# Hop stage of a graph kernel: slots aligned to 128 edges instead of 256, weight sums taken by ScalarE, a six-deep state ring and loads by three tiles

**Profile.** How to read it: one execution, slowest core, us unless ns; L and a number is a source line. 1 busy time by engine, 2 the same in 40 slices (tenths; PEclk the granted TensorE clock), 3 DMA queues, 4 the chain that set the end, 5 groups by cost and what they waited for, 6 DMA issues and landing times. The chain is left out here.

```text
span 7639.2 us, 121432 instructions
## 1 busy us (share of the span) xinstructions
PE 5168.5 (68%) x27793; PEld 3295.1 (43%) x27793; DVE 4178.2 (55%) x9617; ACT 2866.3 (38%) x5568; POOL 3343.5 (44%) x3809
## 2 busy tenths in 40 slices
PE   8200006775430387866886999996999996999995
PEld 4100002223420133333443766764766664766674
DVE  9300007997559998962001655554655554655554
ACT  0000004554332486840000544443545443554443
POOL 2777771111100000000000777774777774777773
PEclk9555558998665699988998999998999998999998
DMA  0000001115933121235775666666666665666665
GB/s 17 2 2 2 2 2 61 72 75 209 410 138 115 65 70 50 69 104 188 253 254 179 138 132 133 133 132 104 136 133 132 133 132 100 137 133 132 132 132 85
DMA packets 710891, 883.51 MB, mean 116 GB/s; under 512 B 127562, under 2 KB 611648, under 8 KB 691456
## 3 DMA queue, kind: packets, MB, share of 16 engines
q1 hardware_dynamic: 575632, 588.69, 28.7%
q0 software_dynamic: 129968, 291.21, 15.4%
q10 hardware_dynamic: 5184, 2.38, 0.1%
HBM read 648.43 MB, written 340.71 MB: 129 GB/s over the span
## 5 line engine op out<-in xcount | busy, mean ns | idle before, releaser
L1736 POOL DMA_INDIRECT hop_tail_rows<-nodes,hop_tail_at x2568 | 2435.0, 948 | 3005.3 <-DVE hop_tail_at L1880 2227.0
L1921 DVE TENSOR_TENSOR hop_rt<-hop_tail_rows,hop_ps_rel 128x512 f32<-128x512 f32 x642 | 441.4, 688 | 986.8 <-DMA hop_tail_rows<-nodes,hop_tail_at 948.1
L342 POOL DMA_INDIRECT slots<-sort_rec,sort_pos_i x806 | 777.8, 965 | 377.4 <-issue 245.5
L1826 ACT COPY hop_rtT<-hop_ps_rtT 128x512 f32<-128x512 f32 x642 | 376.5, 586 | 1363.2 <-PE hop_ps_rtT L1755 1358.1
L1785 PEld LDWEIGHTS hop_ps_sum<-hop_rt,hop_exT 128*128 128x128 f32 x5136 | 678.1, 192 | 320.2 <-issue 303.7
L1798 PE MATMUL hop_ps_logit<-hop_right,hop_left 128*128 128x256 f32 x2568 | 726.0, 405 | 0.0
L1778 PE MATMUL hop_ps_right<-hop_rtT,graph_kw 128*128 128x512 f32 x1284 | 718.6, 642 | 0.7 <-ACT hop_rtT L1826 0.7
L1785 PE MATMUL hop_ps_sum<-hop_rt,hop_exT 128*128 128x129 f32 x5136 | 683.8, 276 | 6.1 <-ACT hop_exT L1831 6.1
L1266 PE MATMUL asum_ps<-asum_e_all,asum_lhs 128*99 128x416 f32 (+3 forms) x1600 | 575.0, 503 | 153.0 <-DVE asum_e_all L1229 153.0
L1838 ACT ACTIVATE hop_ex<-hop_ps_logit,hop_neg_max 128x256 f32<-128x256 f32 x1284 | 539.4, 472 | 310.3 <-DVE hop_neg_max L1910 298.8
L707 PE MATMUL count_acc<-all_zerosb 128*128 128x391 bf16 x2 | 0.8, 506 | 899.3 <-PEq L230 899.3
(11 more groups left out here) (427 smaller groups left out, 9156.4 us busy)
## 6 DMA issues: line engine op xcount, KB each, us to landing
cum<-count_cum POOLq DMA_DIRECT2D x368, 391.0 KB
agg_cnt<-cnt SPq DMA_DIRECT2D x75, 1562.5 KB, 7.4
state<-hop_state SPq DMA_DIRECT2D x642, 129.0 KB
hop_kinds<-type_rows SPq DMA_DIRECT2D x642, 128.0 KB
hop_left<-left SPq DMA_DIRECT2D x1284, 64.0 KB
hop_tail_rows<-nodes,hop_tail_at POOLq DMA_INDIRECT x2568
cntT<-split_cntT POOLq DMA_DIRECT2D x25, 1600.0 KB, 31.8
split_cum<-cum SPq DMA_DIRECT2D x25, 1564.0 KB
```

What stands on the lines that cost most here:

```text
L342: pool.indirect_dma_start(d.slots, bass.IndirectOffsetOnAxis(ap=pos_i[:, j:j + 1], axis=0), rec[:, j, :].bitcast(I32), None).then_inc(scat ...
L1736: pool.indirect_dma_start(tail_rows[b][:, j, :], None, table_rows, bass.IndirectOffsetOnAxis(ap=tail_at[b][:, j:j + 1], axis=0)).then_inc( ...
L1921: nc.vector.tensor_tensor(rt[s.slot(6)][:, :, 0:D], tail_rows[s.slot(6)][:, :, :], ps_rel[:, :].rearrange("p (j f) -> p j f", f=D), ALU.mu ...
```

**Timings so far.**

- median of 3 runs: 7630.38 us
- the profiled execution's own time, and its span: 7640.86 us, 7639.2 us
- mean granted TensorE clock: 0.862
- busy share of the span: TensorE, weight loads: 68%, 43%
- busy share: VectorE, ScalarE, GpSimd: 55%, 38%, 44%
- GpSimd, indirect gathers of the three hops (x2568): 2435.0 us busy, 948 ns mean
- traffic over the span: 883.51 MB, 129 GB/s of HBM

**Task.**

```python
for _ in range(N_HOPS):                      # 3
    h = agg[head]; t = agg[tail]             # 103125 x 128 each
    left = h @ q_w
    right = jnp.tanh(rel * t @ k_w)
    att = jnp.sum(left * right, axis=1)
    seg_max = segment_max(att, head)
    e = jnp.exp(att - seg_max[head])
    seg_sum = segment_sum(e, head)
    msg = (e / seg_sum[head])[:, None] * rel * t
    summed = segment_sum(msg, head)
    agg = summed / maximum(cnt, 1.0)[:, None]
    agg = agg / maximum(norm(agg), 1e-12)
    out = out + agg + entity_emb
```

**Modification.** Each window's edges are padded to a multiple of 128. That gives NT = 208 tiles (832 chunks of 128 edges instead of 856), each with four sub-tiles (HS = 4), so four `left` matrices, four logit products of 128 columns, four exponentials and four state updates for a tile, and 832 state rows of 128 x 129 for a hop instead of 428. The exponentials add up their own rows (`accum_out`), a scan on VectorE carries the sum of weights, and the product loses its column of ones. Kinds and head rows are loaded for three tiles with one DMA. The state update comes one step later, the state ring is six deep, and the registers that hold the last state row of each window are read at the start of a hop.

```diff
-SUB = 2
+SUB = 1
 SG = SUB * P
 HS = J // SUB
 NT = -(-(E + W * (SG - 1) + W - 1) // SG // HS)
...
-        kinds = [m.sb(f"kinds{b}", [P, S], BF16) for b in range(6)]
-        head_row = [m.sb(f"head_row{b}", [HR, S], BF16) for b in range(6)]
+        kinds = [m.sb(f"kinds{b}", [P, BT, S], BF16) for b in range(2)]
+        head_row = [m.sb(f"head_row{b}", [HR, BT, S], BF16) for b in range(2)]
...
-        rt = [m.sb(f"rt{b}", [P, J, MW]) for b in range(6)]
+        rt = [m.sb(f"rt{b}", [P, J, D]) for b in range(6)]
...
-        state = [m.sb(f"state{b}", [P, HS, MW]) for b in range(3)]
+        state = [m.sb(f"state{b}", [P, HS, MW]) for b in range(SB)]      # SB = 6
+        weight = [m.sb(f"weight{b}", [P, HS]) for b in range(3)]
...
             def load(s):
                 b = s.slot(6)
-                since(sp, hot_ready, s, 6)
-                sp.dma_start(kinds[b][:, :], type_rows[bass.ds(s.t, 1), :]...).then_inc(loads_in[b], 16)
+                if s.r % BT == 0:                                          # BT = 3, B = 6
+                    n = min(BT, NT - s.t) if isinstance(s.t, int) else BT
+                    since(sp, hot_ready, s, B - BT + 1)
+                    sp.dma_start(kinds[s.r // BT][:, 0:n, :]..., type_rows[bass.ds(s.t, n), :]...)
+                    since(sp, logits_ready, s, B - BT + 1)
+                    sp.dma_start(head_row[s.r // BT][:, 0:n, :], head_rows[:, bass.ds(s.t, n), :])
                 since(sp, logits_ready, s, 6)
-                sp.dma_start(head_row[b][:, :], head_rows[:, bass.ds(s.t, 1), :]...)
...
             def store(s):
                 sp.wait_ge(state_ready, (s.t + 1) * HS)
+                sp.wait_ge(den_ready, s.t + 1)
...
-                if s.lag(8).exists(NT):
-                    store(s.lag(8))
+                if s.lag(9).exists(NT):
+                    store(s.lag(9))
...
-                    mm = nc.tensor.matmul(ps_sum[...][:, u // 2, (u % 2) * MW:(u % 2 + 1) * MW],
+                    mm = nc.tensor.matmul(ps_sum[...][:, u * D:(u + 1) * D],
                                           exT[s.slot(2)][:, j * P:(j + 1) * P], rt[s.slot(6)][:, j, :], ...)
...
                     act_ex = nc.scalar.activation(ex[s.slot(2)][:, at], ps_logit[s.slot(2)][:, at], ACT.Exp,
-                                                  bias=neg_max[s.slot(2)][:, u:u + 1])
+                                                  bias=neg_max[s.slot(2)][:, u:u + 1], accum_out=weight[s.slot(3)][:, u:u + 1])
...
             def states(s):
-                b = s.slot(3)
-                dve.wait_ge(messages_summed, s.t + 1)
+                b, n = s.slot(SB), s.slot(3)
                 dve.wait_ge(scale_ready, s.t + 1)
...
+                nc.vector.tensor_tensor_scan(state[b][:, :, D], scale[n][:, :], weight[n][:, :], state[(b - 1) % SB][:, HS - 1, D:MW],
+                                             ALU.mult, ALU.add).then_inc(den_ready, 1)
+                dve.wait_ge(messages_summed, s.t + 1)
                 for u in range(HS):
...
-                    nc.vector.scalar_tensor_tensor(state[b][:, u, :], was, scale[b][:, u:u + 1], ps_sum[...], ALU.mult, ALU.add)
+                    nc.vector.scalar_tensor_tensor(state[b][:, u, 0:D], was, scale[n][:, u:u + 1], ps_sum[...], ALU.mult, ALU.add)
...
-                if s.lag(4).exists(NT):
-                    states(s.lag(4))
-            pipeline(dve, NT, LAG, B, step)
+                if s.lag(LAG + 1).exists(NT):
+                    states(s.lag(LAG + 1))
+            pipeline(dve, NT, LAG + 1, B, step)
```

More of the change, by code:

```diff
@@ L1597, in hop_edges @@
     LAG = 4
+    BT = B // 2
     G = -(-W // 4)
-    SUMS = 2 if HS <= 2 else 1
+    SUMS = 2
+    SB = 6
     HALF_W = 13
@@ L1634, in hop_edges @@
         ps_exT = m.ps("ps_exT", [P, S])
-        ps_sum = [m.ps(f"ps_sum{b}", [P, -(-HS // 2), 512]) for b in range(SUMS)]
+        ps_sum = [m.ps(f"ps_sum{b}", [P, S]) for b in range(SUMS)]
         banks = [ps_rtT[:, :], ps_right[:, :], ps_logit[0][:, :], ps_logit[1][:, :], ps_exT[:, :]]
-        banks += [ps[:, x, :] for ps in ps_sum for x in range(-(-HS // 2))]
+        banks += [ps[:, :] for ps in ps_sum]
         loads_in = [m.sem(f"loads_in{b}") for b in range(6)]
+        batch_in = [m.sem(f"batch_in{b}") for b in range(2)]
         rows_in = [m.sem(f"rows_in{b}", pool_dma=True) for b in range(6)]
-        state_out = [m.sem(f"state_out{b}") for b in range(3)]
+        state_out = [m.sem(f"state_out{b}") for b in range(SB)]
+        den_ready = m.sem("den_ready")
         issue = m.sem("issue")
@@ L1688, in _ @@
                              leftT[:, w0 * P:w1 * P].rearrange("f (w n) -> f w n", n=P)).then_inc(left_out, 16)
+            ends = [sp.value_load(k.sub_last[0:1, w:w + 1], min_val=0, max_val=NU - 1) for w in range(HALF_W)]
             def load(s):
                 b = s.slot(6)
-                since(sp, hot_ready, s, 6)
-                sp.dma_start(kinds[b][:, :],
-                             type_rows[bass.ds(s.t, 1), :].rearrange("s x -> (s x)").partition_broadcast(P)).then_inc(loads_in[b], 16)
+                if s.r % BT == 0:
+                    n = min(BT, NT - s.t) if isinstance(s.t, int) else BT
+                    since(sp, hot_ready, s, B - BT + 1)
+                    sp.dma_start(kinds[s.r // BT][:, 0:n, :].rearrange("p s x -> p (s x)"),
+                                 type_rows[bass.ds(s.t, n), :].rearrange("s x -> (s x)").partition_broadcast(P)).then_inc(batch_in[s.r // BT], 16)
+                    since(sp, logits_ready, s, B - BT + 1)
+                    sp.dma_start(head_row[s.r // BT][:, 0:n, :], head_rows[:, bass.ds(s.t, n), :]).then_inc(batch_in[s.r // BT], 16)
                 since(sp, logits_ready, s, 6)
-                sp.dma_start(head_row[b][:, :], head_rows[:, bass.ds(s.t, 1), :].rearrange("r s x -> r (s x)")).then_inc(loads_in[b], 16)
                 if not s.at_least(1):
@@ L1705, in store @@
                 sp.wait_ge(state_ready, (s.t + 1) * HS)
+                sp.wait_ge(den_ready, s.t + 1)
                 sp.dma_start(d.state[bass.ds(s.t * HS, HS), :, :].rearrange("u p f -> p u f"),
-                             state[s.slot(3)][:, :, :]).then_inc(state_out[s.slot(3)], 16)
+                             state[s.slot(SB)][:, :, :]).then_inc(state_out[s.slot(SB)], 16)
             def step(s):
@@ L1711, in step @@
                     load(s)
-                if s.lag(8).exists(NT):
-                    store(s.lag(8))
[L1714 to L1717, removed]
+                if s.lag(9).exists(NT):
+                    store(s.lag(9))
+            pipeline(sp, NT, 9, B, step)
+            for b in range(SB):
+                sp.wait_ge(state_out[b], 16 * ((NT + SB - 1 - b) // SB))
             for w in range(HALF_W):
-                sp.dma_start(st[:, w, :], d.state[bass.ds(at[w], 1), :, :].rearrange("u p f -> p (u f)")).then_inc(st_in[0], 16)
+                sp.dma_start(st[:, w, :], d.state[bass.ds(ends[w], 1), :, :].rearrange("u p f -> p (u f)")).then_inc(st_in[0], 16)
             if again:
@@ L1754, in turn_products @@
                 for j in range(J):
-                    mm = nc.tensor.transpose(ps_rtT[:, j * P:(j + 1) * P], rt[s.slot(6)][:, j, 0:D], k.ident[:, :])
+                    mm = nc.tensor.transpose(ps_rtT[:, j * P:(j + 1) * P], rt[s.slot(6)][:, j, :], k.ident[:, :])
                 mm.then_inc(rt_turned, 1)
@@ L1784, in messages @@
                     u = j // SUB
-                    mm = nc.tensor.matmul(ps_sum[s.slot(SUMS)][:, u // 2, (u % 2) * MW:(u % 2 + 1) * MW],
+                    mm = nc.tensor.matmul(ps_sum[s.slot(SUMS)][:, u * D:(u + 1) * D],
                                           exT[s.slot(2)][:, j * P:(j + 1) * P], rt[s.slot(6)][:, j, :],
@@ L1793, in logits @@
                 ps = ps_logit[s.slot(2)]
-                pe.wait_ge(loads_in[s.slot(6)], (s.uses(6) + 1) * 16 * (2 + HS))
-                nc.tensor.matmul(ps[:, :], k.head_sq[:, :], head_row[s.slot(6)][:, :], start=True, stop=False, skip_group_check=True)
+                pe.wait_ge(loads_in[s.slot(6)], (s.uses(6) + 1) * 16 * HS)
+                pe.wait_ge(batch_in[s.r // BT % 2], (s.k + s.r // B + 1) * 32)
+                nc.tensor.matmul(ps[:, :], k.head_sq[:, :], head_row[s.r // BT % 2][:, s.r % BT, :], start=True, stop=False, skip_group_check=True)
                 for u in range(HS):
@@ L1821, in _ @@
                 nc.scalar.copy(cols[:, at], banks[g][:, 0:at.stop - at.start]).then_inc(cols_ready, 1)
+            ends = [act.value_load(k.sub_last[0:1, w:w + 1], min_val=0, max_val=NU - 1) for w in range(HALF_W, W)]
             def products(s):
@@ L1835, in exponentials @@
                 since(act, ex_turned, s, 2)
+                since(act, den_ready, s, 3)
                 for u in range(HS):
@@ L1861, in _ @@
             nc.scalar.activation(one[:, :], k.ones[:, 0:1], ACT.Sqrt)
```

(34 more changed lines are left out.)

**Estimate beforehand.** GpSimd's gathers were taken to bound the kernel at 5.0 us a tile; 7630 - 90 for 18 fewer tiles + 5 for sorting and register reads gave about 7545 us, range 7515 to 7690.

**After the run.** Faster: a run takes 1.6% less time than it did.

The kernel after takes 7511.12 us (median of 4 runs, 7509.86 to 7518.04) beside 7631.37 us of the kernel before (4 runs of it): a ratio of 0.9843, 95% interval 0.9825 to 0.9860.

What follows compares the result with a forecast made beforehand.

Steps and rivals of the forecast that it cites:

- the pace: Inside a hop, GpSimd's four gathers of 1.25 us each set 5.0 us a tile, before and after the change.
- the tiles: Over three hops, six tiles of 214 dropped in each: 18 x 5.0 = 90 us less.
- the added work stays under 5.0 us a tile: Per tile: VectorE about 3.9 us, some 4.6 with gaps; ScalarE 3.85; TensorE no change or 0.1 us less.
- The strongest way to a slower kernel: Doubled `left` and state DMA adds 1.1 us a tile; queueing at 5.3 us gives about 7730 us; chance of slower 0.24.
- the sum's last term: Outside the tile loop: sorting 832 sub-tiles costs a few us, registers read ahead return as much; entered as +5 us.
- the term that was mis-sized: At a hop's end, registers read ahead give back as much as sorting costs, a few us.

**Why the prediction was right on the pace and the tiles, and wrong in size.**

The main cause of the 120 us is that GpSimd issues 72 gathers fewer, 18 tiles of four at 1.25 us a gather: from the first to the last gather the three hops take 89.6 us less, 90 were forecast. The changed kernel with 214 tiles took 87 us more than with 208, in both with different rows in the chunks that hold no edge.

That GpSimd sets the pace was right. The kernels before and after both issue 160 gathers in a steady 200 us. With three gathers a tile instead of four in the changed kernel, a quarter of the messages left out, the pace went from 5.0 to 4.76 us, TensorE was busy 99% of the time, and the kernel took 7385 us in its one run.

That the added work stays under 5.0 us a tile was right. TensorE was put at no change or 0.1 us less, and went from 4.71 to 4.69 us a tile. VectorE was put at 3.9 us and came to 3.75. ScalarE was put at 3.85 and came to 3.13: the read of the accumulator has a duration of 203 ns in the profile, but it overlaps its neighbours, and an exponential of 128 columns with its read follows the one before at 0.34 us (four start at 5214.25, 5214.60, 5214.95 and 5215.29), not at 0.55.

The strongest way to a slower kernel, DMA traffic that stretches a tile to 5.3 us, did not come. Traffic rose from 132 to 184 GB/s and the DMA share from 0.63 to 0.73, not to the 0.85 that was worked out with 42 ns a packet. The pace stayed at 5.0 us. The term itself, 1.1 us a tile of all 16 engines for the doubled `left` and state, was near: going from alignment at 256 to 128 in the changed kernel adds 0.99 us. What was left out is what the loads by three tiles give back: with the alignment at 256 the changed kernel's SyncE queue took 30.8% of the engines, that of the kernel before 40.6%, for the same megabytes; of the parts in that kernel only those loads change what the queue moves in a steady stretch, though they were not tried alone.

The step that failed is the sum's last term, "registers read ahead of the hop's end give as much back" as sorting costs. It stood for everything at a hop's end, and though by its words the two cancel, the sum puts them at +5 us. From the last gather to the work on the loaded rows the three hops became 43.6 us shorter, and no cost of sorting shows (+2.0 us ahead of the first gather, within the 4.3 us by which that stretch differs from trace to trace). Two things are in it.

- The larger is a mechanism that the forecast lacked. Tiles at the end of a hop that hold no edge gather one and the same row of the table for every slot. Such a gather holds the DMA engines five times as long, 0.82 instead of 0.16 us a packet, and a tile of them takes 7 to 9 us instead of 5. Alignment to 256 leaves 6.5 such tiles in a hop, alignment to 128 leaves 3.25, and the time from the last gather to the last product fell by 29.0 us over the three hops. In the kernel before, different rows for those tiles and nothing else saved 69 us (ratio 0.991) and cut that stretch from 67.5 to 9.1 us; in the kernel after the same edit saved 22 us of span and cut it from 38.6 to 17.2. So gathers of one row cost 58.4 us there before and 21.4 after, 37.0 less, of which other parts of the change take 8.1 back. The prediction counted tiles at one price, although the waits of the last tiles of a hop stood in the trace.
- The smaller is the term that was mis-sized. Reading the registers ahead alone saved 17 us (0.9979, interval 0.9970 to 0.9988), and in the changed kernel the stretch from the last state update to the work on the loaded rows is 10.3 us shorter over three hops. "A few us" had been allowed. SyncE stood 7.5 us between its last state store and the first load of a state row before, 2.7 us after.

The six state buffers, the loads by three tiles, the weight sums on ScalarE and the later state update show no gain together; none of them was tried alone. All of them with the registers read ahead, but with the alignment at 256, took 7640 us beside 7646 us of the kernel before (0.9990, interval 0.9981 to 1.0000): the registers' gain and rows that land about 4 us later at a hop's end nearly cancel. Which of these parts delays those rows was not isolated.

Slow gathers also reach SyncE's transfers. Near the end of the first hop of the kernel before, between 5220 and 5250 us, gathers of one row took 83.0% of the 16 engines and SyncE's queue 19.1%, together the whole of them. At 5269 us VectorE had stood 4.82 us for a state store of SyncE's to land; with different rows no such wait is there. The Trainium skill, page "DMA: Bandwidth & Descriptors", section "Issuing engines are not separate DMA queues", says that the DMAs started by the different engines end up on the same 16 engines and interleave there. The trace agrees, with the two shares that add up to the whole.

**What to carry to other kernels.**

Count what the limiting queue has to issue, and price a change of tiling by that count times its pace; here 72 gathers at 1.25 us. Then look at the last tiles of a loop whose bound is a worst case: what do they fetch when they hold nothing? An index of 0 in every slot of an empty chunk is here one row fetched 3,328 times in a hop (26 x 128), and spreading such indices, one VectorE instruction, is worth 69 us before the change and 22 us of span after it. Register reads behind a loop can stand in full view at its end (17 us over three hops here), so read them ahead of it.

**What the runs showed of the hardware.**

- Indirect gathers of 128 rows of 512 B run at 1.25 us each on GpSimd (0.95 busy and 0.30 of "issue"), but for one of 3.4 to 4.5 us near the start of each later hop, whatever rows they name; what differs is when the rows land. With one row repeated, a packet of 2 KB took 0.82 us of a DMA engine, with different rows 0.16 us.
- ScalarE's accumulator read adds far less than its duration: 203 ns in the profile, while exponential and read together repeat every 0.34 us. Without the read, two exponentials of 256 columns took 0.42 us each.
- The mean time of a packet follows what is moved. In a steady 200 us SyncE's queue took 46 ns of an engine a packet in the kernel before (28,424 packets, 40.6%), 41 ns in the changed kernel aligned to 256 (23,881, 30.8%) and 35 ns aligned to 128 (45,607, 50.5%). A share worked out with the mean of another mix came out too high.
